# Four more products of a zero block in each score step of the first two head groups

## What was changed

In each of the ten steps `S:0.q.f`, after the mask has been added and before the strips' products, two products per bank are added: the zero block's first 128 columns against its 256 columns read twice, 512 columns in all, summed into the bank that is open. They add zero.

```diff
                         firsts = sorted({col for _, _, _, col, _ in S_FILL[f]})
                         for bank in range(2):
                             hide_later(banks[:, bank], firsts, big_ident, mask_t, False)
+                        if j == 0:
+
+                            for bank in range(2):
+                                for _ in range(2):
+                                    pe.matmul(banks[:, bank], still[:, 0:P], still[:].unsqueeze(1).to_broadcast([P, 2, S // 2]), start=False, stop=False)
                         for n, (bank, head, kt, col, width) in enumerate(S_FILL[f]):
```

## The computation

```python
x = L0_attn_x                                   # (8, 512, 256)
xn = layernorm(x)
q, k, v = split(xn @ Wq), split(xn @ Wk), split(xn @ Wv)      # 16 heads of 16
q_amp, k_amp = amp_norm(q), amp_norm(k)
q_phi, k_phi = pi * tanh(split(xn @ Wqp)), pi * tanh(split(xn @ Wkp))
scores = (q . k + lam * (q_cos . k_cos + q_sin . k_sin)) * scale
attn = softmax(where(causal, scores, -inf))
out = (attn @ v) @ Wo
ffn = (silu(xn @ wg.T) * (xn @ wu.T)) @ wd.T
result = x + out + ffn
```

## Baseline

| | us |
|---|---|
| median of 3 runs (134.5 to 135.55) | 135.31 |
| the profiled execution | 134.83 |
| its span on the slowest core, core 4 | 133.0 |
| its span on the fastest core, core 2 | 128.1 |
| TensorE busy on core 4 | 104.9 (79%) |
| VectorE busy | 78.0 (59%) |
| ScalarE busy | 53.2 (40%) |

### Its profile

One profiled execution on the slowest core, in us unless ns is written; L12 is line 12 of the kernel. 1 busy time (PEld: TensorE's weight loads), 2 busy tenths in 40 slices (PEclk: granted clock), 3 DMA queues, 4 the chain that ended last, 5 costly groups with the idle time before them and its releaser, 6 DMA issues.

```text
span 133.0 us, 1879 instructions; the slowest of 8 cores (128.1 to 133.0 us)
## 1 busy us (share of the span) xinstructions
PE 104.9 (79%) x721; PEld 51.9 (39%) x721; DVE 78.0 (59%) x112; ACT 53.2 (40%) x68; POOL 40.7 (31%) x32
## 2 busy tenths in 40 slices
PE   6957800288776899799989399999649999999960
PEld 4733300123573343244444132533224553775540
DVE  1786469930699999989789985344634030022141
ACT  3150445619340031188796324330603275646110
POOL 6920698394009909004329260000000000000000
PEclk9999995559999599999999965557975799999999
DMA  3997998036000075500000147700000000000005
GB/s 117 183 308 244 303 248 168 6 79 155 7 0 0 0 199 124 154 5 0 0 2 1 30 135 183 132 0 0 0 6 0 0 1 5 0 0 0 0 5 163
DMA packets 5954, 9.86 MB, mean 74 GB/s; under 512 B 680, under 2 KB 3256, under 8 KB 5944
## 3 DMA queue, kind: packets, MB, share of 16 engines
q1 hardware_dynamic: 5944, 9.72, 28.0%
HBM read 4.46 MB, written 0.52 MB: 37 GB/s over the span
## 4 chain that ended last, share of the span: by engine, by line
PE 64%; DVE 20%; issue 5%; DMA 4%; ACT 3%; SPq 1%; DVEq 0%
PE ps_w L756 9%; PE ps_m L912 8%; PE ps_ot L936 7%; DVE row_max L619 5%; PE ps_w L824 5%; PE ps_m L920 5%; DMA probs<-in_Wk 4%; PE ps_m L767 4%; PE ps_w L745 4%; PE ps_w L799 4%; PE ps_ot L824 4%; PE ps_w L872 3%; DVE w_f L256 3%; PE ps_w L767 3%; PE ps_ot L945 2%
## 5 line engine op out<-in xcount | busy, mean ns | idle before, releaser
L489 ACT ACTIVATE probs<-ps_m 128x1024 f32<-128x1024 f32 x20 | 20.4, 1023 | 31.1 <-PE ps_m L920 31.0
L912 PE MATMUL ps_m<-stacks 128*128 128x512 f16 (+3 forms) x64 | 14.5, 346 | 0.5 <-DVE row_max L619 0.5
L619 DVE TENSOR_REDUCE row_max<-ps_w 128x2 f32<-128x768 f32 (+2 forms) x12 | 10.0, 865 | 7.7 <-PE ps_w L767 7.7
L799 PE MATMUL ps_w<-amp_work,same_head 128*128 128x512 f32 x8 | 5.6, 843 | 9.5 <-DVE amp_work L599 9.5
L936 PE MATMUL ps_ot<-probs,v_sb 128*17 128x512 f32 (+3 forms) x128 | 11.4, 483 | 0.0
L745 PE MATMUL ps_w<-x_hi,w_f 128*128 128x512 f16 x32 | 8.2, 378 | 4.0 <-issue 2.1
L619 DVE TENSOR_REDUCE row_max<-ps_m 128x2 f32<-128x1024 f32 (+2 forms) x12 | 10.0, 859 | 0.8 <-PE ps_m L767 0.8
L649 DVE RECIPROCAL recip<-ps_ot 128x16 f32<-128x16 f32 x4 | 1.0, 258 | 13.7 <-PE ps_ot L945 13.7
L920 PE MATMUL ps_m<-strips 17*128 17x512 f16 (+3 forms) x64 | 8.9, 337 | 0.0
L872 PE MATMUL ps_w<-strips 16*128 16x384 f16 (+3 forms) x32 | 4.8, 366 | 5.1 <-DVE row_max L619 4.2
L912 PEld LDWEIGHTS ps_m<-stacks 128*128 128x128 f16 x64 | 6.2, 108 | 5.8 <-issue 2.4
(11 more groups left out here) (136 smaller groups left out, 215.3 us busy)
## 6 DMA issues: line engine op xcount, KB each, us to landing
stacks<-cs_part SPq DMA_DIRECT2D x12, 256.0 KB, 3.5
stacks<-dot_part SPq DMA_DIRECT2D x4, 256.0 KB, 4.2
probs<-in_w_gate SPq DMA_DIRECT2D x1, 768.0 KB, 7.9
probs<-in_w_up SPq DMA_DIRECT2D x1, 768.0 KB, 9.6
probs<-in_w_down SPq DMA_DIRECT2D x1, 768.0 KB, 12.2
x_in<-in_x SPq DMA_DIRECT2D x2, 256.0 KB, 3.0
strips<-dot_part SPq DMA_DIRECT2D x4, 128.0 KB, 4.2
out<-x_in SPq DMA_DIRECT2D x2, 256.0 KB, 2.4
```

The source lines that it names most:

```text
L489: act.activation(probs[:, q, f], m_banks(s), ACT.Exp, scale=SCORE).then_inc(exp_done, 1)
L619: ins = dve.tensor_reduce(row_max[:, j, q, qt, f % 2::2], m_banks(s)[:, :, c0:c1], AX_X, ALU.max)
L799: ins = pe.matmul(ps_w[:, z], same_head[:], amp_work[j][:, z], start=True, stop=True)
L912: pe.matmul(banks[:, bank, col:col + width], stacks[:, j, h, KEY, kt * P:(kt + 1) * P], stacks[:, j, h, QRY, kt * P:S], start=(n < 2), sto ...
```

## Forecast, written ahead of the run

It took VectorE's maxima waits, then TensorE at reduced clock, as bounds. Products add 5.7 us; core 0 regains 1.8: 131.9 + 5.7 - 1.8 = 135.8 us, kernel time 1.8 above the longest span; forecast 136.9 us, range 133.0 to 139.8.

## On the chip

The edit cost 1.9% of the run time.

| | before | after |
|---|---|---|
| median of 4 runs, us | 135.39 | 137.97 (137.90 without the run of 148.18) |
| the profiled execution, us | 134.83 | 137.5 |
| its span on the slowest core, us | 133.0 (core 4) | 135.7 (core 3) |
| its span on the fastest core, us | 128.1 | 131.8 |
| mean of the eight spans, us | 131.2 | 133.9 |

The ratio is 1.019, with a 95% interval of 1.0106 to 1.0273: slower. In some executions pairs of cores (4 and 5, say) run at a mean clock of at most 0.81; such cores, and the times of such executions, 148.18 us among them, are left out from here on, and on the chip of the first four experiments that leaves no time of the kernel before.

The account below looks back on a forecast made before the run.

Parts of the forecast that it names:

- the 5.7 of the forecast: Both head groups: time the 40 products add to the path at an unchanged clock, 5.7 us.
- Four products cost 0.86 us a score step: Score steps of both groups: four products cost 0.86 us at full clock, the ten steps 8.6 us.
- the two waits, of 0.46 and 2.25 us: Group 0.0 score steps: idle TensorE stretches take 2.7 of the products' 4.3 us, and 1.6 us stay.
- all of 4.3 us but 0.2: Group 0.1, where TensorE is nearly full: of the products' 4.3 us some 0.2 us are taken up.
- The clock's fall from 76 us on: First half-clock stretch, after the 2.25 us wait: expected to go, worth 6.9 us on core 4, 1.8 on core 0.
- the core that had lost 6.9 us to the clock: Core 4, the slowest before, clock 0.57 over 16 us: gets about 1 us shorter.
- one that had lost 1.8: Core 0, clock 0.89 over 16 us: pays 5.7 us, gains 1.8, going from 131.9 to 135.8 us.
- The second stretch at half clock: After the waits behind group 0.1's last score step: should stay, 3.4 us on core 0.
- The strongest counter-case: Fuller TensorE halves or removes the second half-clock stretch and late waits shrink: about 133.5 us; faster by over 1%, chance 0.22.
- the 1.8 us between span and time: Whole kernel: its time stands 1.8 us above the longest core span.
- the lower bound of 136.4: Slowest core's forecast time, 136.4 to 137.6 us; cores with clock 0.79 were to end near 134.6 us.

Follow-up runs that it names:

- the first four experiments: Changed kernel with all 40 products again: 137.49 us; only the first group's 20: 134.35, 134.65; only the second's 20: 144.53 to 146.38; ten before the 2.25 us wait: 139.73 to 141.74.

## Afterwards

### Why the prediction of a slower kernel, 136.9 us, was right

The main cause: the 40 zero products take 8.6 us of TensorE's own time, and only a part of it is paid back. On average over the cores the waits gave 2.7 us and the half-clock stretch that went gave 3.2 us, (1 - clock) x 16 us with clocks of 0.57, four of 0.79 and three of 0.89. That leaves 2.7 us; measured between the first score step of the first and of the third head group were 2.5 us, 30.81 to 33.30. The kernel went from 135.39 to 137.97 us, a ratio of 1.019 (1.0106 to 1.0273).

The sum came out so well in part by luck, since its two terms were both too large. With ten products in the wait of 2.25 us alone, the two groups took 28.05 us (27.57 to 28.29 on eight cores): the stretch at half clock had cost 2.8 us (30.81 to 28.05) and not 3.2, and the 40 products net of the waits cost 5.25 us (28.05 to 33.30) and not the 5.7 of the forecast.

- Four products cost 0.86 us a score step, it was said: measured from the mask's product to the strips', 0.21 us became 1.07. Right.
- In the first group the two waits, of 0.46 and 2.25 us, would take up 2.7 of 4.3 us and 1.6 would stay. Neither wait has idle time left; the group takes 13.20 us, against 11.82 on cores that were at full clock before: 1.4 us stay. Right within 0.2 us.
- In the second group all of 4.3 us but 0.2 would be pure cost; no row stood behind the 0.2. With its 20 products left out and the rest as changed, the two groups took 3.97 us less, so 0.3 us were taken up. Right.
- The clock's fall from 76 us on would go, since the products fill the wait ahead of it. It did, on all eight cores (1.00 from 76 to 92 us). This was shown from both sides. With ten products in that wait alone, no core fell to half clock there, and the kernel took 131.06 and 133.12 us, against 134.79, 135.1 and 137.62 us for the kernel before on that chip (mean spans 127.87 and 131.20 us). With 20 products only behind the wait, the wait stayed at 2.24 us, the clock was 0.89 on every core, and the kernel took 138.12, 138.32 and 140.05 us. The Trainium skill, "TensorE: Matmul & The Clock Gate", section "What's actually happening", says that "the default state is throttled, and activity releases the throttle"; the trace agrees (0.57 to 0.89 behind the idle wait, 1.00 where products fill it), and a block of zeros counts as activity.
- By core: the core that had lost 6.9 us to the clock would gain about 1 us, one that had lost 1.8 would pay 3.9. Over the two groups core 4 went from 34.13 to 33.35 us and core 0 from 29.55 to 33.36. Right there, but not for the spans: core 4 went from 133.0 to 134.4 us, since it began its score steps 2.0 us later, and core 0 from 131.9 to 133.7.
- The second stretch at half clock would stay, as the change does not reach the waits there. It did: on all cores 0.79 from 92 to 108 us, where waits of 0.73 to 0.83 and 1.51 us stand. Two cores had 0.89 before and lost 1.8 instead of 3.4 us; that is 0.4 us on average more, a cost that the prediction did not count for the mean. The strongest counter-case, that fuller work ahead would shorten this stretch and give 133.5 us, did not come about.

The total missed by 1.07 us. Part of it is a slip in the sum: the core forecast to end last was core 0 at 135.8 us, which with the 1.8 us between span and time gives 137.6; the lower bound of 136.4 belongs to cores that would not end last, and 136.9 is about the middle of the two. The rest lies within what the base was off: the sum was built on one execution, 134.83 us, where the median before is 135.39, 0.56 us more.

That the longest span came out at 135.7 us against the forecast 135.8 is luck: core 0 ended at 133.7, and core 3 came last. After the change the last core is the one that reached its first score step latest, and that time changes from run to run (core 0: 67.60 us before, 66.80 after; core 3: 67.03 and 68.74). The forecast's own terms as a mean of all cores (5.7 - 3.2 = 2.5 us), added to the median of 135.31 known then, give 137.8 us.

### What to carry to other kernels

Work that only keeps TensorE's clock up pays where TensorE waits anyway, and costs nearly its full time elsewhere: ten products of 0.215 us each, in the place of a wait of 2.25 us, held the clock and added nothing to the first group (11.83 us), while 40 spread over ten steps held the same clock and made the kernel 1.9% slower. For each such product ask whether the engine would have been idle then. And where the cores differ in clock, set up the sum core by core or by the mean of the cores, and compare the same stretch on all of them: the slowest core before and the slowest after can differ for another reason altogether.

### What the runs showed of the hardware

Behind a wait of 2.25 us between two dense stretches TensorE fell from 2.4 to 1.2 GHz on all eight cores of the kernel before (mean clock 0.57 to 0.89 from 76 to 92 us), and with ten products in that wait it did not, though a wait of 0.46 us some 8 us ahead stayed. Whether 2.25 us would be enough without that one was not tried. This fall came only after the wait, when TensorE was at work again (with 20 products in the second group, on one core, work began again at 75.17 us and ran at half clock at 76.78 us). The second fall can come inside a wait: on core 0 of the kernel before the clock is 0.94 from 94 to 96 us and 0.50 from 96 to 98 us, so it fell at some 95.8 us, in the wait of 1.51 us that ended at 96.20. Products of zeros were activity enough to hold the clock. What varies is how long the dip lasts: the same program ran at half clock for 3.4, 6.8 or 13.6 us on different cores of one execution, and on core 4 the 13.6 us went by with TensorE never idle (16.00 of 16 us busy). With zero products only behind the wait, fourteen cores in two profiles all showed the mildest of these; why was not tried. Without the dip the cores become alike: the two head groups took 33.24 to 33.36 us on all eight, where they had differed by 4.9 us.
